# Routing weights applied to the result of each expert's second product instead of to its hidden values

**Profile.** The page is one execution under the profiler, slowest core; times in us unless marked ns, Lnnn a source line. Parts: engine busy times, 40 slices in busy tenths (PEclk is TensorE's granted clock), DMA queues, the critical chain, the costliest instruction groups (busy, mean ns, idle before and its releaser), DMA issues.

```text
span 645.5 us, 11239 instructions
## 1 busy us (share of the span) xinstructions
PE 571.0 (88%) x3180; PEld 263.1 (41%) x3180; DVE 555.6 (86%) x839; ACT 451.7 (70%) x654; POOL 100.4 (16%) x135
## 2 busy tenths in 40 slices
PE   3665699898989998999899998969899999999996
PEld 3340112222222222222222223346577777777774
DVE  6879979989999999989899984566889989989986
ACT  1230268768878888878788876626788888888885
POOL 2680000000040000000000004000233233233220
PEclk9885579989999999999899999958999999999999
DMA  6159402211222112220223002000010001001002
GB/s 195 38 125 340 74 3 51 51 36 18 50 51 50 26 26 49 50 43 8 49 50 50 3 1 67 1 1 1 1 34 29 19 16 31 18 16 32 1 0 65
DMA packets 34270, 28.54 MB, mean 44 GB/s; under 512 B 5324, under 2 KB 32124, under 8 KB 34248
## 3 DMA queue, kind: packets, MB, share of 16 engines
q1 hardware_dynamic: 31800, 25.12, 17.3%
q10 hardware_dynamic: 2448, 3.15, 1.4%
HBM read 20.74 MB, written 7.47 MB: 44 GB/s over the span
## 4 chain that ended last, share of the span: by engine, by line
PE 59%; DVE 20%; issue 8%; SPq 3%; DMA 3%; ACT 3%; POOL 1%; DVEq 1%; ACTq 0%; POOLq 0%
PE bank_o L1109 15%; DVE neg_max L815 14%; PE bank_e L1096 8%; PE bank_m L1086 5%; PE bank_m L1239 4%; PE bank_m L1241 4%; PE bank_m L1240 4%; PE bank_e L1253 4%; PE bank_e L1250 3%; PE bank_e L1251 3%; PE bank_m L1234 2%; SPq L357 1%; ACT prob L631 1%; DMA q_rows<-q_part 1%; DMA x_sb<-in_x 1%
## 5 line engine op out<-in xcount | busy, mean ns | idle before, releaser
L631 ACT ACTIVATE prob<-bank_e 128x512 f32<-128x512 f32 (+1 forms) x346 | 261.8, 802 | 101.2 <-PE bank_e L1096 97.0
L815 DVE TENSOR_REDUCE neg_max<-bank_m 128x1 f32<-128x1024 f32 x256 | 295.6, 1214 | 19.1 <-PE bank_m L1086 18.2
L1086 PE MATMUL bank_m<-Ks,Qs 48*128 48x512 bf16 x512 | 136.6, 412 | 28.6 <-DVE neg_max L815 24.2
L1096 PE MATMUL bank_e<-Qs,Ks 50*128 50x512 bf16 x512 | 144.6, 396 | 11.7 <-ACT prob L631 9.9
L1109 PE MATMUL bank_o<-prob,Vs 128*32 128x512 f32 x1024 | 141.8, 627 | 2.0 <-DVE attn L835 1.0
L1096 PEld LDWEIGHTS bank_e<-Qs,Ks 50*128 50x128 bf16 x512 | 41.3, 94 | 164.9 <-ACT prob L631 130.2
L1005 DVE TENSOR_TENSOR g_lo<-gc_sb,g_hi 128x512 fp32r<-128x512 f32 x128 | 95.0, 783 | 6.9 <-ACT g_hi L696 1.8
L696 ACT CAST g_hi<-gc_sb 128x512 fp32r<-128x512 f32 x128 | 77.5, 621 | 26.6 <-DVE gc_sb L1001 26.6
L1001 DVE TENSOR_TENSOR gc_sb<-g_sb,bank_m 128x512 f32<-128x512 f32 x128 | 81.9, 680 | 14.6 <-ACT g_sb L691 12.9
L691 ACT ACTIVATE g_sb<-bank_m,bias 128x512 f32<-128x512 f32 x128 | 85.4, 688 | 7.2 <-PE bank_m L1241 5.4
L1239 PE MATMUL bank_m<-h_hi,w_hi 128*128 128x512 f32 x128 | 63.0, 492 | 0.8 <-ACT g_sb L691 0.8
(11 more groups left out here) (153 smaller groups left out, 487.3 us busy)
## 6 DMA issues: line engine op xcount, KB each, us to landing
Qs<-q_rows SPq DMA_DIRECT2D x32, 192.0 KB, 4.3
Ks<-k_rows SPq DMA_DIRECT2D x32, 192.0 KB, 4.6
w_st<-in_w SPq DMA_DIRECT2D x32, 128.0 KB, 2.1
x_sb<-in_x SPq DMA_DIRECT2D x2, 512.0 KB, 5.3
out_dram<-x SPq DMA_DIRECT2D x4, 256.0 KB, 2.5
k_rows<-k_part ACTq DMA_DIRECT2D x1, 768.0 KB, 6.5
q_rows<-q_part ACTq DMA_DIRECT2D x2, 384.0 KB, 7.8
k_rows<-k_part SPq DMA_DIRECT2D x1, 576.0 KB, 6.1
```

Of the source, the lines that this page charges most:

```text
L631: act.activation(prob[:, at:at + wide, :], bank_e[:, bank * TB:(bank + wide) * TB].rearrange("p (a t) -> p a t", t=TB), ACT.Exp, scale=flo ...
L815: dve.tensor_reduce(neg_max[q][:, r:r + 1], bank_m[r % 2][:, :], AX.X, ALU.max, negate=True).then_inc(max_ok, 1)
L1086: mm = pe.matmul(bank_m[r % 2][:, half * TB:(half + 1) * TB], Qs[q][rows, hh, t * P:(t + 1) * P], Ks[q][rows, hh, :], start=True, stop=True)
L1096: pe.matmul(bank_e[:, bank * TB:(bank + 1) * TB], Ks[p][rows, hh, at * P:(at + 1) * P], Qs[p][rows, hh, :], start=True, stop=True).then_in ...
```

**Old kernel.**

| what | value |
|---|---|
| median of 3 runs | 648.7 us (648.01 to 650.12) |
| the profiled execution | 647.37 us, span in the trace 645.5 us |
| busy in the span: TensorE, VectorE, ScalarE, GpSimd | 571.0, 555.6, 451.7, 100.4 us |
| 490 to 530 us (expert loop): TensorE, VectorE, ScalarE, GpSimd | 40.0, 36.2, 33.2, 10.9 us busy, granted clock 1.00 |
| 420 to 440 us (between attention and experts): TensorE, VectorE, ScalarE | 15.1, 10.8, 5.4 us busy, granted clock 0.57 |
| mean in 460 to 630 us: Gelu L691, high part L696 (ScalarE) | 688, 621 ns |
| the same: multiplication L1001, low part L1005 (VectorE) | 680, 797 ns |
| chain that ended last, by engine | TensorE 59%, VectorE 20%, issue 8% |

**Computes.**

```python
x = x + ga * attention(layernorm(x) * (1 + ca) + sa)
h = layernorm(x) * (1 + cb) + sb
probs = softmax(h @ router_w + router_b)          # 16 experts
topw, topi = top_k(probs, 4); topw /= sum(topw)   # c[e]: 0 where e is not chosen
for e in range(16):                               # w1 [16,128,256], w2 [16,256,128]
    acc += (gelu(h @ w1[e] + b1[e]) @ w2[e] + b2[e]) * c[:, e]
x = x + gb * acc
```

**Modification.** The routing weights, transposed on TensorE in float32 (eight tiles by sixteen experts are 128 rows), are stored in DRAM by expert, and for each step one row of 512 values is brought back to all 128 partitions by a DMA. The hidden values are no longer multiplied. VectorE takes the second product's result from PSUM, adds b2 (a column of `bias`) and multiplies it by the weights; GpSimd adds that to a total in SBUF. The second product uses two banks in turn, the hidden products four half banks. The first steps are ordered so that three blocks' expert steps are issued ahead of the last block's output projection and routing. The selector and b2 tables and their loads go; b2 is loaded transposed.

```diff
+        def store_weights(sp, t, low, count):
+            tiles = slice(t, t + count)
+            sp.dma_start(comb_rows.rearrange("e (t q) -> t e q", q=P)[tiles, :, :],
+                         combT[low:low + count * E, t // KT, :]).then_inc(comb_out, 16)
+
+        def bring_weights(sp, e, s, k, n):
+            wait(sp, part_ok, s - NCB + 1)
+            sp.dma_start(cb[k % NCB][:, :], comb_rows[bass.ds(e, 1), n * TB:(n + 1) * TB].rearrange("e t -> (e t)")
+                         .partition_broadcast(P)).then_inc(cb_in[k % NCB], 16)
...
-            wait(pool, y_mm, used)
-            pool.tensor_tensor(bias[p][:, :], b1_sb[:, bass.ds(e * ICH, ICH)], ones_w[:, 0:ICH],
+            wait(pool, part_ok, used)
+            pool.tensor_tensor(bias[p][:, 0:ICH], b1_sb[:, bass.ds(e * ICH, ICH)], ones_w[:, 0:ICH],
+                               ALU.mult).then_inc(bias_ok, 1)
+            pool.tensor_tensor(bias[p][:, ICH:ICH + 1], b2T_sb[:, bass.ds(e, 1)], ones_w[:, 0:1],
                                ALU.mult).then_inc(bias_ok, 1)
...
+            def add_part(s, k, n, adds):
+                pool.wait_ge(part_ok, s + 1)
+                wait(pool, acc_ok, adds - NBLK + 1)
+                pool.tensor_tensor(acc[:, n, :], acc[:, n, :], part[:, k % 2, :], ALU.add).then_inc(acc_ok, 1)
...
-                    act.wait_ge(gc_ok, s * ICH + c + 1)
+                    act.wait_ge(gelu_ok, s * ICH + c + 1)
                     wait(act, y_mm, s - 1)
-                    act.copy(g_hi[:, q, c, :], gc_sb[:, q, c, :]).then_inc(ghi_ok, 1)
+                    act.copy(g_hi[:, q, c, :], g_sb[:, q, c, :]).then_inc(ghi_ok, 1)
...
+                if k == 0:
+                    out_projection(NBLK - 1)
+                if k == 1:
+                    take_weights(0)
+                    modulate_h2(NBLK - 1)
                 if k == 3:
-                    take_weights(NBLK - 1)
+                    route_exp(1)
+                if k == 4:
+                    take_weights(1)
...
-                act.wait_ge(y_mm, E * NBLK - (NBLK - 1) + n)
-                wait(act, y_tr, n - 1)
-                act.activation(yT[:, n % 2, :], bank_y[n], ACT.Copy, scale=gb_c[:, n // 2:n // 2 + 1]).then_inc(yT_ok, 1)
+                act.wait_ge(acc_ok, (E - 2) * NBLK + n + 1)
+                act.activation(acc[:, n, :], acc[:, n, :], ACT.Copy, scale=gb_c[:, n // 2:n // 2 + 1]).then_inc(scaled, 1)
...
-                    dve.tensor_tensor(gc_sb[:, q, c, :], g_sb[:, q, c, :], bank_c[q], ALU.mult).then_inc(gc_ok, 1)
...
+            def weighted(s, k, p, n, turn, adds, first=False):
+                dve.wait_ge(y_mm, s + 1)
+                dve.wait_ge(cb_in[k % NCB], (turn + 1) * 16)
+                if first:
+                    dve.wait_ge(route_mm, n + 1)
+                else:
+                    wait(dve, acc_ok, adds)
+                dve.scalar_tensor_tensor(out=acc[:, n, :] if first else part[:, k % 2, :], in0=bank_y[k % 2],
+                                         scalar=bias[p][:, ICH:ICH + 1], in1=cb[k % NCB][:, :],
+                                         op0=ALU.add, op1=ALU.mult).then_inc(part_ok, 1)
...
+            choose(0)
+            weigh(0)
+            low_parts(0, 0)
+            residual(1)
+            low_parts(1, 1)
+            normalise2(1)
+            low_parts(2, 2)
+            weighted_early(0)
+            low_half(NBLK - 1)
+            route(1)
+            low_parts(3, 3)
+            weighted_early(1)
+            weighted_early(2)
+            choose(1)
+            weigh(1)
...
-                wait(pe, gc_ok, (s - 1) * ICH)
-                pe.matmul(bank_c[q], select_sb[:, bass.ds(e, 1), :].rearrange("k e m -> k (e m)"), combT[:, cols],
-                          start=True, stop=True).then_inc(cb_mm, 1)
...
+            early_hidden(0)
+            turn_sums(NSTEP - 1)
+            early_hidden(1)
+            pe.wait_ge(attn_ok, NSTEP)
+            turn_attention(NBLK - 1)
+            turn_weights(0)
+            early_sum(0)
+            out_product(NBLK - 1)
+            early_hidden(2)
+            early_sum(1)
+            turn_normalised(NBLK - 1)
+            early_hidden(3)
+            early_sum(2)
+            router(NBLK - 1)
```

More of the change, by code:

```diff
@@ L51 @@
 ICH = I // P
+NCB = 4
 EPS = 1e-5
@@ L98, in block_program @@
         k_rows = nc.dram_tensor("k_rows", [B, H * D, TERMS, T], BF16, kind="Internal").ap()
+        comb_rows = nc.dram_tensor("comb_rows", [E, B * T], F32, kind="Internal").ap()
         shift_rows = nc.dram_tensor("shift_rows", [NBUF, NSHIFT, MAXU, P], BF16, kind="Internal").ap()
@@ L152, in block_program @@
         comb = sb("comb", [P, NT, E])
[L153 to L159, removed]
+        combT = sb("combT", [P, B, P])
+        b2T_sb = sb("b2T_sb", [P, E])
         b1_sb = sb("b1_sb", [P, E * ICH])
-        bias = [sb(f"bias{i}", [P, ICH]) for i in range(2)]
+        bias = [sb(f"bias{i}", [P, ICH + 1]) for i in range(2)]
         hT = sbp("hT", [P, B * T])
@@ L192, in block_program @@
         g_sb = sb("g_sb", [P, 2, ICH, TB])
-        gc_sb = sb("gc_sb", [P, 2, ICH, TB])
         g_hi = sb("g_hi", [P, 2, ICH, TB], F32R)
         g_lo = sb("g_lo", [P, 2, ICH, TB], F32R)
-        yT = sb("yT", [P, 2, TB])
+        part = sb("part", [P, 2, TB])
+        acc = sb("acc", [P, NBLK, TB])
+        cb = [sb(f"cb{i}", [P, TB]) for i in range(NCB)]
         bank_e = psum("bank_e", [P, EB * TB])
@@ L207, in block_program @@
         bank_w = [bank_m[0][:, 0:TB], bank_m[0][:, TB:2 * TB], bank_m[1][:, 0:TB], bank_x]
-        bank_y = [bank_s[0], bank_s[1], bank_o[:, :], bank_x]
-        bank_h = [bank_m[0][:, 0:TB], bank_m[0][:, TB:2 * TB]]
-        bank_c = [bank_m[1][:, 0:TB], bank_m[1][:, TB:2 * TB]]
+        bank_y = bank_s
+        bank_t = [bank_o[:, :], bank_x]
         in_mod = sem("in_mod")
@@ L288, in block_program @@
         combT_ok = sem("combT_ok")
-        b2_step = sem("b2_step")
+        comb_out = sem("comb_out")
+        cb_in = [sem(f"cb_in{i}") for i in range(NCB)]
         w_in = [sem(f"w_in{i}") for i in range(2)]
@@ L300, in block_program @@
         y_mm = sem("y_mm")
-        yT_ok = sem("yT_ok")
+        part_ok = sem("part_ok")
+        acc_ok = sem("acc_ok")
+        scaled = sem("scaled")
         y_tr = sem("y_tr")
@@ L309, in block_program @@
         GROUPS = (range(0, NBLK - 1), range(NBLK - 1, NBLK))
-        TOP_BASE = (0, 2 * (NBLK - 1) * BT + 8, 2 * NBLK * BT + 16)
-        N_MODIN, N_PROJ, N_CONST, N_LATE = 2, 5, 5, 5
+        TOP_BASE = (0, 2 * (NBLK - 1) * BT + 4)
+        N_MODIN, N_PROJ, N_CONST, N_LATE = 2, 5, 4, 2
         N_ZEROED = 1 + NBUF
@@ L318, in block_program @@
             + [(0, NBLK - 1), (1, NBLK - 2), (1, NBLK - 1)]
+        FIRST = [BEGINNING.index((0, n)) for n in range(NBLK)]
+        ADDS = [sum(j not in FIRST for j in range(k)) for k in range(2 * NBLK)]
         def wait(eng, s, value):
@@ L438, in _ @@
                                  ones_row[:, :]).then_inc(ones_ok, 16)
[L441 to L444, removed]
             sp.wait_ge(part_hi, 4)
@@ L460, in _ @@
             bring_shift(sp, 1, 1)
+            sp.dma_start(b1_sb[:, :], b1T).then_inc(in_late, 16)
+            sp.dma_start(b2T_sb[:, :], b2.rearrange("e c -> c e"), allow_slow_non_contiguous=True).then_inc(in_late, 16)
             with sp.Fori(0, LOOPS) as i:
@@ L472, in _ @@
             load_weights(sp, 1, 1)
-            with sp.Fori(1, E // 2) as pair:
-                for p in range(2):
-                    load_weights(sp, pair * 2 + p, p)
+            sp.wait_ge(combT_ok, 1)
+            store_weights(sp, 0, 0, KT)
+            store_weights(sp, KT, 0, BT)
+            sp.wait_ge(pv_mm, NSTEP * KT)
+            sp.wait_ge(comb_out, 32)
+            for k, (p, n) in enumerate(BEGINNING):
+                if k == 4:
+                    load_weights(sp, 2, 0)
+                if k == FIRST[NBLK - 1]:
+                    sp.wait_ge(combT_ok, 2)
+                    store_weights(sp, KT + BT, BT * E, BT)
+                    sp.wait_ge(comb_out, 48)
+                bring_weights(sp, p, k, k, n)
+            load_weights(sp, 3, 1)
+            with sp.Fori(1, E // 2 - 1) as i:
+                for k, (p, n) in enumerate(REGULAR):
+                    bring_weights(sp, i * 2 + p, i * 2 * NBLK + k, k, n)
+                    if n == NBLK - 1:
+                        load_weights(sp, i * 2 + (p + 2), p)
+            for k, (p, n) in enumerate(REGULAR):
+                bring_weights(sp, E - 2 + p, (E - 2) * NBLK + k, k, n)
             o_t = out.rearrange("b (n p) c -> p (b n) c", p=P)
@@ L561, in _ @@
                 pool.tensor_tensor(rstd[:, r], veps[:, r], neg_half[:, r], ALU.pow).then_inc(rstd2, 1)
[L564 to L568, removed]
+            def add_part(s, k, n, adds):
+                pool.wait_ge(part_ok, s + 1)
+                wait(pool, acc_ok, adds - NBLK + 1)
```

(149 more changed lines are left out.)

12 lines of the change are left out of this document (4 added, 8 removed).

**Predicted.** TensorE was taken to bound the loop before, with four engines nearly full after the change. Savings of 6 us (loop) and 9 us (boundary) less 1.5 us (end) gave 13.5 us, so 635.2 us, between 627 and 644 us.

**Effect.** The edit cost 2.0% of the run time.

| what | before | after |
|---|---|---|
| median | 649.4 us (4 runs, 648.0 to 651.2) | 662.2 us (4 runs, 657.7 to 664.5) |
| ratio, 95% interval | | 1.020 (1.015 to 1.026) |
| the profiled execution; its span | 647.37; 645.5 us | 660.35; 658.6 us |
| busy in the span: TensorE, VectorE, ScalarE, GpSimd | 571.0, 555.6, 451.7, 100.4 us | 568.1, 562.9, 443.2, 206.3 us |

The account below looks back on a forecast made before the run.

Parts of the forecast that it names:

- TensorE bounds the loop before, and twelve products would take 2.77 us: In the expert loop, TensorE is always busy: 13 products, 3.0 us a step; without the selector product it needs 2.77 us.
- VectorE and GpSimd together run at 0.63 of their speeds, so VectorE needs 2.85 us a step and 6 us come back in 56 steps: In the expert loop, both slow each other to about 0.63; a step takes 2.89 us, 6 us saved over 56 steps.
- strongest way to the other side: In the loop, GpSimd and VectorE exclude each other fully on SBUF operands: 3.35 us a step, about 660 us; slower: 0.09.
- Filling the boundary with expert products saves 9 us: Between the first routing result and first expert product, 16.1 us before, expert products now fill the stretch: 9 us saved.
- The end loses 1.5 us: At the kernel's end, a weighted pass and a GpSimd addition join the chain: 1.5 us lost.
- The sum: Over the whole kernel, 6 + 9 - 1.5 = 13.5 us saved, giving 635.2 us.

**Why the prediction was wrong.**

**The main cause.** The change hands a 512-column addition in SBUF to GpSimd in every expert step, and while it runs, VectorE's subtractions of two SBUF tiles (g_lo, the low part of the hidden values, two a step) stand still. Alone two of them take 1.30 us; with GpSimd's other passes and this addition one took 1.28 us in the mean, and VectorE, idle for 1.0 of 150 us, became the bound at 3.08 us a step. With the addition cut to 2 columns (the totals are then not formed) and nothing else changed, the kernel took 644.0 in place of 662.2 us and a step 2.76 us, the twelve products of TensorE. That the holding off is the cause, and not an engine that waits for GpSimd's result, was shown by putting such additions into the old kernel, read by nobody: 647.8 us became 665.6 us, with g_lo at 1.08 in place of 0.80 us and the multiplication that reads PSUM unchanged, at 0.68 us. The addition is the largest cost, 18 us, but not the only one: the new order around the end of attention cost 8.6 us more, as told below, and with both taken back the kernel took 630.9 us, 18 us under the kernel before.

**TensorE bounds the loop before, and twelve products would take 2.77 us.** Right: 2.76 us a step once VectorE was free.

**VectorE and GpSimd together run at 0.63 of their speeds, so VectorE needs 2.85 us a step and 6 us come back in 56 steps.** This is one of two steps that failed. The mechanism was right, the size was not. The rate came from passes of the weight cutting that take 0.6 to 0.7 us alone, beside which a pair of g_lo took 2.07 us, 0.77 us of it standing still. A 512-column addition holds one g_lo up for nearly all of its length: 37 of 98 g_lo between 490 and 640 us took 1.76 to 1.78 us, 0.65 us of work and about 1.12 us of standing still, and in the old kernel an addition that starts ahead of g_lo takes 1.29 us. The addition is released by VectorE's weighted pass (which multiplies the second product's result by the routing weights), and the two g_lo are VectorE's next instructions, so they meet by design and not now and then: in three steps of four one g_lo takes these 1.77 us, and in the fourth it meets the cutting of weights. VectorE's sum by rows is then 1.30 + about 1.1 + 0.67 us for the weighted pass (from its start at 526.77 us to that of the next g_lo at 527.44 us), 3.07 us, and 3.08 was measured. From the first step with the third expert (step 9) to the last, step 64, the kernel lost 4.0 us where 6 us were to be won; without the addition it won 14.2 us.

The Trainium skill, in "SBUF — State Buffer", section "SBUF: two separate sides", calls the ports that VectorE and GpSimd share an exclusive lock, held for a whole instruction, for a VectorE instruction with two SBUF inputs against a GpSimd one that reads SBUF. The trace agrees for g_lo (1.12 us of standing still in 1.77) and for the multiplication with a PSUM operand (0.68 us with and without additions). The "strongest way to the other side" of the prediction counted every GpSimd microsecond as exclusive, 3.35 us a step and 660 us. The total of 662.2 us is near it by luck: the step took 3.08 us, and most of the loss lies outside the loop. A pass of GpSimd holds g_lo up for less than its own length, 1.12 us for an addition of 1.29 us, so a sum of whole lengths comes out too high.

**Filling the boundary with expert products saves 9 us.** This is the other step that failed, and by the two traces the larger miss. From attention's last product to step 9 the kernel after took 45.8 us, the one before 48.5 us: 2.7 us won in place of 9. The stretch ahead of it, the tail of attention, which the forecast put at nothing, took 44.2 in place of 35.6 us. Together that is 90.0 against 84.1 us, 5.9 us lost. Two things cost here, and each was moved back:

- The routing products of two blocks, moved among the last scores of attention, lengthened that stretch by some 6 us. They delay the scores that ScalarE waits for, and TensorE's granted clock stood at 0.50 (1.2 GHz) for the last 8 to 10 us of attention: two routing products and the last sixteen sums took 7.2 us there, against 3.8 us for the same work at the full clock in the kernel before. How the 6 us divide, and whether the move or chance lowered the clock, is open. The prediction left this move out. Put back, the stretch took 35.6 us again and the kernel 657.7 us in place of 662.2, though the ranges of the two kernels' four runs overlap.
- The three blocks running ahead: with the old order at the boundary as well it took 653.7 us, 4.0 us less, and step 9 came 44.1 us after attention's last product in place of 46.1 us. The early steps do start early, but each engine works its queue in order. VectorE's first weighted pass stood behind a g_lo that waited for ScalarE, which worked on the last block; TensorE waited 3.8 us for that pass and went on at 1.2 GHz. The first eight steps cannot end before the last block's routing anyway. Its transposed weights were ready 35.9 us after attention's last product (at 464.5 us), and after 31.3 us with the old order.

Two parts of this place were costs that I had counted in words but not in numbers: the weights' way through DRAM (2.06 + 3.11 us on the chain) and GpSimd's cutting of the third expert's weights behind it (2.8 us in which TensorE is idle). They remain with the old order: 5.9 us from the eighth step's first product to the ninth's, against 3.6 us in the kernel before. With the short additions and the old order it was 4.3 us, so more than half of the difference is again GpSimd's additions.

**The end loses 1.5 us.** Right: 1.6 us.

**The sum.** Forecast were 6 and 9 us won and 1.5 us lost. In the two traces they came out as 4.0 lost, 5.9 lost and 1.6 lost, and 1.6 us before the stretches that the change touches, which is within the scatter of executions (the last maxima product starts between 382.8 and 392.0 us, in kernels that are alike up to there).

**What to carry to other kernels.**

An elementwise pass moved to GpSimd is free only while VectorE has no pass with two SBUF operands; if it has, count the moved pass, at up to nearly its full length, as added to VectorE's time, above all when VectorE itself releases it and goes on to such a pass. Check which VectorE passes read one of their two operands from PSUM: here those went on unharmed. Before work is pulled ahead across a boundary, ask in which in-order queue it will stand in front of what ends the stretch, and read the granted clock of the stretches on both sides of it.

**What the runs showed of the hardware.**

GpSimd's bias pass of two columns took 0.65 us in the loop of the kernel after and 0.20 us with short additions. A pass of 0.2 us that meets g_lo waits for it like a long one, so the holding off works both ways: the addition took 1.71 us in the mean, and 1.29 us in the old kernel where it started ahead of g_lo. The Trainium skill, in "GPSIMD Engine Reference", section "1. Specifications", names this contention of the shared SBUF interfaces for VectorE instructions with two SBUF inputs; the trace agrees, with 0.65 against 0.20 us and 1.71 against 1.29 us.

DMA that brings 256 KB into SBUF in every step (3.3 us from issue to landing, 103 to 119 GB/s in all, against 20 GB/s before) held up neither engine: with it and additions of 2 columns TensorE did its twelve products of 0.23 us without a gap, and the g_lo that met no pass of GpSimd took 0.69 us each, as before. The loads of expert weights beside it took longer to land, 3.0 us in the median in place of 2.1 us, and nothing in the loop waited for them.
